# The second edge layer of a four-layer graph network: its per-tile loads made per iteration of eight tiles

**Trace summary.** One profiled execution on the slowest core, in us unless ns is written; L12 is line 12 of the kernel. 1 busy time (PEld: TensorE's weight loads), 2 busy tenths in 40 slices (PEclk: granted clock), 3 DMA queues, 4 the chain that ended last, 5 costly groups with the idle time before them and its releaser, 6 DMA issues. The chain is left out here.

```text
span 4289.2 us, 66207 instructions
## 1 busy us (share of the span) xinstructions
PE 2186.8 (51%) x16733; PEld 1793.4 (42%) x16734; DVE 2516.6 (59%) x6636; ACT 678.4 (16%) x1414; POOL 1851.7 (43%) x1973
## 2 busy tenths in 40 slices
PE   3667999400555555566444423445566653345530
PEld 2457999400444444454322212334455542234310
DVE  5454554688444444454479994445577753445688
ACT  1400000255111111111122220000033420000031
POOL 1267776200456555555600007777500027777300
PEclk9755555555555655566676665555555555555765
DMA  4734443211555666666533321111100011111013
GB/s 118 242 98 119 119 109 95 65 58 58 94 87 94 109 102 106 111 115 115 81 127 145 145 95 27 29 28 29 20 36 36 36 36 29 29 29 29 12 32 57
DMA packets 571900, 332.74 MB, mean 78 GB/s; under 512 B 434472, under 2 KB 506327, under 8 KB 571832
## 3 DMA queue, kind: packets, MB, share of 16 engines
q1 hardware_dynamic: 477192, 276.23, 23.6%
q0 software_dynamic: 94080, 55.29, 10.4%
q10 hardware_dynamic: 560, 0.40, 0.0%
HBM read 195.40 MB, written 136.35 MB: 77 GB/s over the span
## 5 line engine op out<-in xcount | busy, mean ns | idle before, releaser
L712 POOL DMA_INDIRECT A<-tab,idx x1176 | 1136.5, 966 | 398.8 <-issue 289.7
L804 POOL DMA_INDIRECT agg<-ACC,idxs x392 | 612.5, 1562 | 463.0 <-ACT ACC L995 314.4
L1745 DVE TENSOR_TENSOR ACC<-ACC,psum 128x98 f32 (+5 forms) x1176 | 358.4, 305 | 692.1 <-PE psum L1319 373.2
L1319 PE MATMUL psum<-A,oneh 128*128 128x48 bf16 x6960 | 430.8, 214 | 307.3 <-DMA A<-tab,idx 261.3
L1199 PE MATMUL psum<-A 128*128 128x49 f32 x2320 | 522.4, 414 | 71.8 <-DVE A L1731 42.6
L1199 PEld LDWEIGHTS psum<-A 128*128 128x128 f32 x2320 | 505.3, 331 | 88.9 <-DVE A L1731 57.5
L1319 PEld LDWEIGHTS psum<-A,oneh 128*128 128x128 bf16 x6960 | 343.6, 114 | 350.5 <-issue 203.8
L702 POOL COPY idx<-gsrc 128x4 int32 (+1 forms) x294 | 59.5, 202 | 854.6 <-DMA tab<-A 430.7
L1217 PE MATMUL psum<-ident,ACC 128*80 128x128 f32 x196 | 61.2, 416 | 700.1 <-DMA ACC<-srcemb 700.1
L1316 PE MATMUL psum<-oneb,oneh 128*128 128x1 bf16 x1160 | 179.4, 175 | 318.1 <-DMA A<-tab,idx 223.7
L1892 DVE TENSOR_SCALAR oneh<-A,pw 128x512 bf16<-128x512 f16 x292 | 92.0, 370 | 415.9 <-DMA ACC<-srcemb 415.9
(11 more groups left out here) (287 smaller groups left out, 3628.1 us busy)
## 6 DMA issues: line engine op xcount, KB each, us to landing
agg<-A SPq DMA_DIRECT2D x196, 200.0 KB
ACC<-agg SPq DMA_DIRECT2D x112, 350.0 KB, 5.4
A<-srcrow SPq DMA_DIRECT2D x98, 256.0 KB, 3.4
A<-tab,idx POOLq DMA_INDIRECT x1176, 2.5
tab<-ACC SPq DMA_DIRECT2D x49, 324.0 KB, 2.2
tabh<-oneh SPq DMA_DIRECT2D x28, 504.0 KB, 2.9
tab<-A SPq DMA_DIRECT2D x28, 504.0 KB, 2.9
tab<-A SPq DMA_DIRECT2D x49, 288.0 KB, 2.1
```

The costliest lines, as they stand in the source:

```text
L712: pool.indirect_dma_start(to(g * Q + k), None, table[:, :], bass.IndirectOffsetOnAxis(ap=idx[:, g, k:k + 1], axis=0)).then_inc(s_ga[g * Q ...
L804: pool.indirect_dma_start(aggs[k][:, :], bass.IndirectOffsetOnAxis(ap=idxs[:, g, k:k + 1], axis=0), osum[g][:, k, 0:C1], None, compute_op= ...
L1319: mm = pe.matmul(psum[:, 2 * g + k // 2, at:at + H], oneh[:, g * Q + k, tile[w]], gatb[:, g * Q + k, b, :], start=b == 0, stop=b == PARTS - 1)
L1745: link(V.tensor_tensor(a, a, ps, ALU.add))
```

**Old kernel.**

- Time, median of 3: 4289.78 us
- Profiled execution, its own time: 4290.95 us
- Profiled execution, span of the core: 4289.2 us
- TensorE busy over the span: 2186.8 us (51%)
- VectorE busy over the span: 2516.6 us (59%)
- GpSimd busy over the span: 1851.7 us (43%)
- In the stretch 1450 to 1830 us (second edge layer): TensorE, weight loads, VectorE, ScalarE, GpSimd busy: 221.28, 177.26, 180.58, 56.76, 218.58 of 380 us
- The same stretch: granted clock, DMA share: 0.59, 0.65
- Landing of the loads in 1590 to 1640 us, median: `relv`, `drow`, `att`, `vse`: 3.2, 3.4, 3.3, 3.4 us
- Landing of the `HBU` loads there, median: 5.1 and 6.4 us
- Sizes of one load there: `relv`, `drow`, `att`, `vse`; `HBU`: 128, 256, 80, 64; 576 and 396 KB

**Task.**

```
gate = silu(edge_attr @ W1.T + b1) @ W2.T + b2
ei = emb[atom_z[src]]
ej = emb[atom_z[dst]]
adapt_logit = sum(ei * (ej @ adaptW.T), axis=-1)
gate = gate + adapt_logit
msg = gate * h[dst] * (cw * mj)[:, None]        # mj = node_mult[dst], cw from distances
agg = segment_sum(msg, src, num_segments=N)
tot = segment_sum(mj, src, num_segments=N)
agg = agg / clip(tot, 1e-08)
x = layernorm(h + agg) * gamma + beta
```

**Modification.** The four loads are made once per iteration, for eight tiles, into one of two buffers (`s` is the iteration's parity). Iteration `it`'s loads wait until iteration `it - 2` has passed `at`, `rs` and, for `relv`, `oht`. Readers take the half of the buffer that belongs to their group. The buffers grow and move. `slot1`, the `HBU` loads and the scatters stay as they were. The second, rarely entered pass (`gen`) is unrolled by pairs as well; it isn't entered on these inputs.

```diff
-        att = [ACC[:, 160 * s:160 * s + 160].rearrange("p (k c) -> p k c", k=Q) for s in range(2)]
-        vse = [ACC[:, 320 + 128 * s:448 + 128 * s].rearrange("p (k c) -> p k c", k=Q) for s in range(2)]
+        att = [ACC[:, 11300 + 320 * s:11620 + 320 * s].rearrange("p (k c) -> p k c", k=U) for s in range(2)]
+        vse = [ACC[:, 11940 + 256 * s:12196 + 256 * s].rearrange("p (k c) -> p k c", k=U) for s in range(2)]
...
-        relv = [A1[:, 256 * g:256 * g + 256].bitcast(FP16) for g in range(2)]
+        relv = [A1[:, 512 * s:512 * s + 512].bitcast(FP16) for s in range(2)]
+        dsrc = [A1[:, 1024 + 1024 * s:2048 + 1024 * s] for s in range(2)]
...
-            def load1(S, it):
-                for g in range(2):
-                    n = S.group(it, g)
-                    wait(sp, S.at, n - 1)
-                    wait(sp, S.rs, n - 1)
-                    if not S.gathered:
-                        sp.dma_start(relv[g], relrow[bass.ds((it * 2 + g) * (Q * P), Q * P)].partition_broadcast(P)).then_inc(S.al[g], 16)
-                    sp.dma_start(drow[g], srcrow[bass.ds((it * 2 + g) * (Q * P), Q * P)].partition_broadcast(P)).then_inc(S.al[g], 16)
...
-                        sp.dma_start(att[g], attr[bass.ds((it * 2 + g) * (Q * P), Q * P), :].rearrange("(k p) c -> p k c", p=P)).then_inc(S.al[g], 16)
-                    sp.dma_start(vse[g], srcemb[:, bass.ds((it * 2 + g) * (Q * GE), Q * GE)].rearrange("p (k c) -> p k c", k=Q)).then_inc(S.al[g], 16)
+            def load1(S, it, s):
+                if is_reg(it) or it > 1 or S.gathered:
+                    sp.wait_ge(S.at, S.group(it, 0) - 2)
+                    sp.wait_ge(S.rs, S.group(it, 0) - 2)
+                if not S.gathered:
+                    wait(sp, S.oht, it * 2 - 2)
+                    sp.dma_start(relv[s], relrow[bass.ds(it * (U * P), U * P)].partition_broadcast(P)).then_inc(S.al[s], 16)
+                sp.dma_start(dsrc[s], srcrow[bass.ds(it * (U * P), U * P)].partition_broadcast(P)).then_inc(S.al[s], 16)
...
+                    sp.dma_start(att[s], attr[bass.ds(it * (U * P), U * P), :].rearrange("(k p) c -> p k c", p=P)).then_inc(S.al[s], 16)
+                sp.dma_start(vse[s], srcemb[:, bass.ds(it * (U * GE), U * GE)].rearrange("p (k c) -> p k c", k=U)).then_inc(S.al[s], 16)
...
-            def rows1(S, it, g):
+            def rows1(S, it, g, s):
...
-                pe.wait_ge(S.al[g], S.loaded(it, g))
+                pe.wait_ge(S.al[s], S.loaded(it, s))
...
-            def onehots1(S, it, g, w):
+            def onehots1(S, it, g, w, s):
...
-                dve.wait_ge(S.al[g], S.loaded(it, g))
+                dve.wait_ge(S.al[s], S.loaded(it, s))
...
-                        if after is not None and inside(it + 1):
-                            onehots1(S, it + 1, g, after)
+                        if after is not None:
+                            onehots1(S, it + 1, g, after, 1 - s)
```

More of the change, by code:

```diff
@@ L158, in __init__ @@
                 sem("s_" + n) for n in names)
-            self.al = [sem(f"s_al{g}") for g in range(2)]
+            self.al = [sem(f"s_al{s}") for s in range(2)]
             self.sc = [sem(f"s_sc{k}") for k in range(U)]
@@ L163, in group, with loaded @@
         return it * 2 + g + self.groups
[L165 to L168, removed]
+    def loaded(self, it, s):
+        tail = not is_reg(it) and it == IT - 1
+        before = (32 * (IT + 1) + 16 if s == 0 else 32 * (IT - 1)) if self.gathered else 0
+        return it * (self.per // 2) - s * (self.per // 2) + self.per + (16 if tail else 0) + before
     def scattered(self, it):
@@ L347, in build @@
         oht = [oneh[:, Q * g:Q * g + Q, :] for g in range(2)]
-        relv = [A1[:, 256 * g:256 * g + 256].bitcast(FP16) for g in range(2)]
+        relv = [A1[:, 512 * s:512 * s + 512].bitcast(FP16) for s in range(2)]
+        dsrc = [A1[:, 1024 + 1024 * s:2048 + 1024 * s] for s in range(2)]
         gath = [A1[:, 4744 + 288 * g:5032 + 288 * g].bitcast(BF16).rearrange("p (k c) -> p k c", k=Q) for g in range(2)]
         gatu = [A1[:, 5320 + 200 * g:5518 + 200 * g].bitcast(BF16).rearrange("p (k c) -> p k c", k=Q) for g in range(2)]
-        gz = A1[:, S0 + 2200:S0 + 2200 + U * C1]
+        gz = A1[:, 3200:3200 + U * C1]
         aload = [[ACC[:, 5400 + 700 * (4 * s + k):6100 + 700 * (4 * s + k)] for k in range(TABLES)] for s in range(2)]
@@ new lines, in load1 @@
+            def load1(S, it, s):
[6 more added lines that the diff above has]
+                sp.dma_start(dsrc[s], srcrow[bass.ds(it * (U * P), U * P)].partition_broadcast(P)).then_inc(S.al[s], 16)
+                if not is_reg(it) and it == IT - 1:
+                    r = FULL - (T - U)
+                    sp.dma_start(att[s][:, 0:r, :], attr[(T - U) * P:FULL * P, :].rearrange("(k p) c -> p k c", p=P)).then_inc(S.al[s], 16)
+                    sp.dma_start(att[s][0:REST, r, :], attr[FULL * P:N, :]).then_inc(S.al[s], 16)
+                else:
+                    sp.dma_start(att[s], attr[bass.ds(it * (U * P), U * P), :].rearrange("(k p) c -> p k c", p=P)).then_inc(S.al[s], 16)
+                sp.dma_start(vse[s], srcemb[:, bass.ds(it * (U * GE), U * GE)].rearrange("p (k c) -> p k c", k=U)).then_inc(S.al[s], 16)
@@ L600, in _ @@
                 slot1(it, it, SEL[0][3])
-                load1(one, it)
+                load1(one, it, it)
             for a, b, _, nb in SEL:
@@ L604, in _ @@
                     slot1(q * 2, 0, nb)
-                    load1(one, q * 2)
+                    load1(one, q * 2, 0)
                     slot1(q * 2 + 1, 1, nb)
-                    load1(one, q * 2 + 1)
+                    load1(one, q * 2 + 1, 1)
             slot1(IT - 1, 0, SEL[-1][3])
-            load1(one, IT - 1)
+            load1(one, IT - 1, 0)
             for k in range(U):
@@ L622, in _ @@
                 sp.wait_ge(s_gzd, 16 * TABLES * (IT + 1))
-                turns(sp, IT, lambda it: load1(gen, it))
+                pairs1(sp, lambda it, s, w, after: load1(gen, it, s))
                 for k in range(U):
@@ L1216, in rows1 @@
                 for a in range(2):
-                    t = pe.transpose(psum[0:2 * R, g, tile[a]], att[g][:, 2 * a:2 * a + 2, :].rearrange("p k c -> p (k c)"), ident[:, :])
+                    t = pe.transpose(psum[0:2 * R, g, tile[a]], att[s][:, g * Q + 2 * a:g * Q + 2 * a + 2, :].rearrange("p k c -> p (k c)"), ident[:, :])
                 t.then_inc(S.at, 1)
@@ L1260, in layer1, with body @@
             def layer1(S):
-                def body(it, s=0, w=0, after=0):
+                def body(it, s, w, after):
                     for g in range(2):
@@ L1266, in body @@
                         if inside(a[0]):
-                            rows1(S, *a)
+                            rows1(S, *a, s if g == 0 else 1 - s)
                         if inside(b[0]):
@@ L1273, in body @@
                             gates1(S, *a)
-                rows1(S, 0, 0)
+                rows1(S, 0, 0, 0)
                 hidden1(S, 0, 0)
@@ L1277, in layer1 @@
                 gates1(S, 0, 0)
[L1278 to L1281, removed]
+                pairs1(pe, body)
                 equal1(S, IT - 1, 1)
@@ L1891, in onehots1 @@
                 for a in range(w):
-                    note(V.tensor_scalar(oht[g][:, a, :], relv[g], pw[:, a:a + 1], None, ALU.is_equal))
+                    note(V.tensor_scalar(oht[g][:, a, :], relv[s][:, g * Q * P:(g + 1) * Q * P], pw[:, a:a + 1], None, ALU.is_equal))
                 sync()
@@ L1904, in targets1, with messages1 @@
                 V.tensor_scalar(idxs[:, g, :], idf[g], trash, None, ALU.add).then_inc(S.sx, 1)
-            def messages1(S, it, g):
+            def messages1(S, it, g, s):
                 n = S.group(it, g)
-                sl = [slice(k * P, (k + 1) * P) for k in range(Q)]
+                sl = [slice((g * Q + k) * P, (g * Q + k + 1) * P) for k in range(Q)]
                 h, u = hsum[g], usum[g]
-                dve.wait_ge(S.al[g], S.loaded(it, g))
+                dve.wait_ge(S.al[s], S.loaded(it, s))
                 wait(dve, S.os, n - 1)
@@ L1913, in messages1 @@
                 for k in range(Q):
-                    note(V.tensor_scalar(eqm[g][:, k, :], drow[g][:, sl[k]], scol[:, bass.ds(it * U + g * Q + k, 1)], None, ALU.is_equal))
+                    note(V.tensor_scalar(eqm[g][:, k, :], dsrc[s][:, sl[k]], scol[:, bass.ds(it * U + g * Q + k, 1)], None, ALU.is_equal))
                 if S.gathered:
@@ L1933, in messages1 @@
                 note(V.tensor_tensor(qmu, ecol[:, bass.ds(it * U + g * Q, Q)], u[:, :, GE], ALU.mult))
-                link(V.tensor_tensor(uv, u[:, :, 0:GE], vse[g], ALU.mult))
+                link(V.tensor_tensor(uv, u[:, :, 0:GE], vse[s][:, g * Q:(g + 1) * Q, :], ALU.mult))
                 link(V.tensor_reduce(adp, uv, AX.X, ALU.add))
@@ L1945, in layer1, with body @@
             def layer1(S):
-                def body(it, s=0, w=0, after=0):
+                def body(it, s, w, after):
```

(9 more changed lines are left out.)

**Estimate beforehand.** After the change the scatter's own ring was to bound the layer: 5.58 + 4.0 + 0.15, about 9.7 us a group against 10.67. Gaining 0.97 us over 97 groups, 94 us, gave 4196 us, range 4160 to 4235 us.

**Outcome.** The edit cost 0.61% of the run time.

The changed kernel took 4316.43 us (median of 4 runs, 4312.10 to 4317.95) against 4289.50 us for the kernel before beside it: a ratio of 1.0061, 95% interval 1.0044 to 1.0078. It is slower by about 27 us. The profiled execution took 4317.48 us, its core's span 4315.7 us, 26.5 us more than before.

The account below looks back on a forecast made before the run.

Parts of the forecast that it names:

- The loads' wait goes: VectorE's one-hots and TensorE's transposes: their wait for the last load, about 4.3 us a group, goes almost wholly.
- this wait sets the pace: Layer's ring over groups before the change: the wait for the last load is passed on to GpSimd's scatter, 10.67 us a group.
- the scatters' ring: GpSimd's scatters, each group's waiting for the landing of the group before: predicted to set the pace after the change, about 9.7 us.
- 0.97 us a group to spare: Scatters in the layer: only 0.97 us of the 4.3 us load wait is gained per group, over 97 groups.
- One step of the ring: Scatters after the change: 5.58 us to the last start, 4.0 us landing, some 0.15 us to the next start, about 9.7 us.
- 5.58 us to the last start: GpSimd's scatters: time from a group's first to its last start, 5.58 us.
- 4.0 us of landing: Scatter's landing, taken at its median of 4.0 us; 3.6 us would gain some 130 us, 4.4 us some 55 us.
- 0.15 us: Scatters: time from the landing to the next group's first start, predicted as some 0.15 us.
- 94 us were to be gained: Whole layer: predicted gain of 0.97 us a group times 97 groups, 94 us.
- The route to a slower kernel: Loads of eight tiles in one 1 MB burst, every second group's last scatter landing at 6.8 us: about 4330 us; slower 0.04.

**Why the prediction was wrong.**

**The loads' wait goes.** Right. VectorE and TensorE waited some 4.2 us a group for the last of the four loads before, 402 and 418 us in all, and 1.1 and 3.4 us after.

**Before the change this wait sets the pace, and the scatters' ring has 0.97 us a group to spare.** This is the step that failed first. It rested on the profile's row that GpSimd waits only 7.2 us for the scatters ahead and 314.4 us for ScalarE's copy of the sums. The copy named there is one group further on and itself waits for the scatters' landing. In 77 of the 97 steps before, the landing of the last scatter was the last thing that the next group's scatters needed, and they started 0.91 us (median) behind it, as they do in the kernel after. So the ring, in which each group's four scatters wait until all four of the group before have landed, was already the pace. Nearly all of the loads' wait lay hidden behind it. The mean of that last stretch is 1.06 us before and 0.92 us after: those 0.14 us a step, 14 us in the layer, are all that went with the loads' wait.

**One step of the ring is 5.58 us to the last start, 4.0 us of landing and 0.15 us: 9.7 us.** Two of the three terms failed. No run shows the 0.15 us; it is 0.91 us. And the 4.0 us was the median of all scatters before, held fixed when the loads move, where the ring waits for the last of the four. Read from the traces, the mean step is made up so:

| us, mean of 97 steps | first to last start | last scatter's landing | landing to next start | step |
|---|---|---|---|---|
| before | 5.62 | 3.99 | 1.06 | 10.67 |
| after | 5.60 | 4.44 | 0.92 | 10.96 |
| after, with the loads held until the landing | 5.60 | 3.22 | 0.92 | 9.73 |

The landing before is a mixture: 3.1 us (median) in every other group, and 4.9 us in the rest, where the table loads leave beside the last scatter (in one followed, at 1606.74 and 1607.32 us, the scatter at 1607.03 us). After the change the table loads leave behind it (at 1603.55 us, where it was issued at 1601.63 us), and the burst has taken their place in half of the groups: 5.4 us there, 3.2 us in the others. So the landing costs 0.45 us a step more and the loads' wait 0.14 us less, with 0.02 us less between the starts: 0.29 us a step, 28 us lost where 94 us were to be gained.

The kernel with its loads held (run and traced on another chip) has a step of 9.73 us, as the sum says, and is 83 us faster than the kernel before there, where 94 us were forecast. That this agrees is luck. Behind the last start come 3.22 + 0.92 us, not 4.0 + 0.15, and most of the gain, 0.77 us a step, is the shorter landing of the last scatter and not the loads' wait.

**The route to a slower kernel was named, and given 4 chances in 100.** It was this one: every second group's last scatter lands late beside the larger burst, priced at a mean of 11.1 us and 4330 us; 10.96 us and 4316 us were measured. The chance was too low because the place of the burst was left open, as if it were chance. It isn't. VectorE's target indices wait for the same landing that starts a group's scatters (1605.83 after 1605.73 us in the kernel after), and from there VectorE needs 3.4 us until it has read its embeddings (`rs`), which releases the loads. So the loads leave at a fixed place of the step, in the one followed 3.8 us after its first scatter (1609.52 after 1605.73 us) and 1.8 us before its fourth (1611.31 us). The rows of VectorE before have most of this length in them: 2.9 us from its first row of messages (1600.43 us) to the end of the reduction ahead of `rs` (1603.29 us). Before, a half burst of 528 KB left at much the same place of each step (1603.57 us, 2.1 us after a first scatter), and by the 3.1 us of landing in every other group it was out of the way of the last scatter.

**The main cause of the measured outcome** is thus that the change releases one burst of 1056 KB at a fixed place in the scatters' step, just ahead of the last scatter, and the ring waits for that scatter's landing (5.4 us beside the burst, 3.2 us without). Held back by one more wait until the landing, so that the same burst leaves with the next group's first scatter, the last landing is 3.2 us and the kernel took 4192.15 us against 4275.20 for the kernel before on that chip, ratio 0.9806. The changed kernel itself was not run on that chip; its ratio of 1.0061 is from the first. With about half of the burst's bytes left out and its place kept, the ratio was 0.9813. With the reach ahead kept but two half bursts in place of one, it was 0.9940. Whether the loads of the kernel before, made by groups but held in the same way, would gain as much was not tried.

The Trainium skill, "DMA: Bandwidth & Descriptors", section "Queues, rings and completion order", says that a DMA engine takes turns between the queues that have work, a packet at a time. The trace shows packets of both queues side by side, but not at first. These are the queue rows of the kernel after (packets, MB, share of the 16 engines' time; SyncE's loads are q1, the scatters q0), first from 1610.6 to 1613.4 us, then from 1613.4 to 1616.4 us:

```profile
q1 hardware_dynamic: 218, 0.52, 87.2%
q0 software_dynamic: 1, 0.00, 0.0%
```

```profile
q1 hardware_dynamic: 1249, 0.56, 68.1%
q0 software_dynamic: 288, 0.05, 23.6%
```

A scatter has 144 packets, so those of the third and fourth (issued at 1609.45 and 1611.31 us) all move after 1613.4 us, the third's not before 3.9 us from its issue. Those of the undisturbed scatter of 1623.12 us all move between 1624.9 and 1626.2 us, from some 1.8 us after its issue:

```profile
q0 software_dynamic: 144, 0.03, 44.8%
```

So much of the delay lies ahead of a scatter's first packet, while only the loads' packets move. Whether its packets were queued by then, and what held them, no run here shows.

**What to carry to other kernels.**

When a prefetch takes a wait off the path, ask which ring takes over the pace, and at what moment of its step the prefetch will now be released: the signal that frees the buffer moves with the new ring. If the ring's critical transfer shares the DMA engines, release the bulk right after that transfer has landed, not when the buffer happens to be free; here one wait more was worth some 2.5%, by the two ratios to the kernel before (0.9806 against 1.0061, on two chips). A median landing is not a term of a sum where bursts come and go: take the transfer that the ring waits for, and split it by what else is in flight. And before a ring is said to have time to spare, measure from its last landing to its next start, whatever engine the profile names for the wait: 0.91 us in both kernels showed that it had next to none.

**What the runs showed of the hardware.**

A scatter of 128 rows with add, issued by GpSimd, landed 3.1 to 3.4 us after its issue in the steps shown where nothing bulky left beside it. Beside a burst of about 1 MB from SyncE it landed after 5.3 to 6.3 us, even when it was issued 0.07 us ahead of the burst's first load (the third scatter at 1609.45 us, 6.3 us; its issuing lasts until 1611.01 us). The issue on GpSimd took 1.56 us in the median in every kernel, so the delay lies in the transfer, and in the case followed above largely ahead of its first packet: no packet of the two late scatters moved before 1613.4 us.
